# Layer 1's 32 own keys handled for four batches at a time: column tiles, row tiles, and two normalisations merged

## The chip, the cores and the metric

The kernel runs on one core of one Trainium2 chip. The metric is the device time of one execution in microseconds; the median of several runs is compared. Engines are named as the profile names them: PE (TensorE, with PEld for its weight loads), DVE (VectorE), ACT (ScalarE), POOL (GpSimd) and SP (SyncE, which issues most transfers).

## What is computed

Two layers of a latent transformer over 8 batches of 32 latent tokens of width 128 and a context of 8 x 512 tokens. Each layer is a cross attention to the context, a self attention (in layer 1 a linear form with scans), and eight experts of which two count. The part that the change touches is layer 1's cross attention, cut here:

```python
x = x + _L1_xattn_ref(ctx_1024, _layernorm(x, axis=-1), mask_BxS2_bk0, ...)

def _L1_xattn_ref(x, latents, mask, Wq, Wkv, Wout, bout, g_media, b_media, g_latent, b_latent):
    # DIM_HEAD = 64, NUM_HEADS = 16, B, F, Q = 8, 512, 32
    xn = layer_norm(x, g_media, b_media)
    ln = layer_norm(latents, g_latent, b_latent)
    q = (ln @ Wq).reshape(B, Q, NUM_HEADS, DIM_HEAD).transpose(0, 2, 1, 3) * scale
    kv_input = jnp.concatenate([xn, ln], axis=1)
    k, v = jnp.split(kv_input @ Wkv, 2, axis=-1)          # 512 context keys + 32 own keys
    sim = jnp.einsum('bhqd,bhfd->bhqf', q, k)
    sim = jnp.where(full_mask[:, None, None, :], max_neg, sim)   # own keys are never masked
    alphas = jax.nn.softmax(sim, axis=-1)
    out = jnp.einsum('bhqf,bhfv->bhqv', alphas, v)
    return out.transpose(0, 2, 1, 3).reshape(B, Q, HIDDEN) @ Wout + bout
```

The latents are normalised twice: once plainly (`_layernorm`), once with a gain and a shift (`g_latent`, `b_latent`).

## The kernel before

All is float32. The 256 latent tokens are two tiles of 128 rows (`t` = 0, 1), each with four batches (`BT`). Everything that follows a tile's tokens runs as a chain for that tile; tile 1 is one stage behind tile 0, so that layer 1's attention of tile 0 runs beside the end of layer 0 of tile 1.

The order of the work is written out by hand, one table for each of PE, ACT, DVE and POOL (`PE_ORDER` and so on). A word such as `scores1.2.3` is a block: kind, then its numbers (batch or tile, then group or chunk). The same kind may stand in DVE's or in ACT's table, and that decides which of the two does the copy. Every engine takes its blocks strictly in order and waits by semaphores. PE's results go through a ring of seven PSUM banks (`RING`): block number n takes bank n mod 7 and waits until block n − 7 has been copied. An eighth bank, `acc`, takes the value products.

Layer 1's keys and values are never formed. The queries are multiplied by the key weights (`q1`, then `qk`), after which scores are products with the normalised context itself (`xnT`) and with the normalised latents (`latT`); the values come back through `oT1` and `out1`. The blocks of one batch `b` are:

- `lat1.b`: the scores against the 32 own keys, 4 products of 128x32 on PE (one per group of four heads); DVE takes their minimum of the negated scores (`nlat`) and writes them negated behind the 512 others (`big[..., S:]`).
- `scores1.b.g`: the 512 context scores of group g; DVE adds the mask and folds the row's extreme into `nmax`, then ACT takes the exponential over 544 columns.
- `norm1.b`: DVE takes the reciprocal, POOL scales the four groups (`normalise`).
- `p1T.b.c`: PE transposes chunk c of the weights for the four groups; c = 0 to 3 are context, c = 4 the own 32 columns.
- `av1.b.c`: the value products into `acc`; c = 4 is the product with the own rows, on 32 rows of PE's array. `yT.b` copies `acc` out.

`qk.t.n` is four products on 64 rows of the array, for odd or even heads. `ln.3.t`, `ln.4.t` and `lat.t` on DVE, with a power on POOL after each `ln`, make the two normalisations: statistics, power, normalise into `xln`, statistics of `xln`, power, normalise into `lat`, gain, shift. `lat.t` on PE is the transpose that starts a tile's attention.

The other names: `prep`, `scores0`, `p0T`, `av0` are layer 0's cross attention; `weight.*` are transposes of weight matrices; `dproj` to `dout` are layer 0's self attention; `hid0`, `act0`, `y0` its experts (nine, chained through DVE, ACT, POOL and PE); `lin`, `linout`, `hid1`, `y1` belong to layer 1; `cnorm` on POOL normalises the context.

A product in float32 is two instructions on PE in the profile, a transpose is one.

Of the kernel before, what the change touches and what calls it, by code (L numbers as in the profile page):

```python
# [42 lines left out]
start prep.0.0 prep.0.1 prep.0.2 prep.1.0 scores0.0.0 prep.1.1 scores0.0.1 bcast.0 scores0.0.2 scores0.0.3 bcast.1  # L43
prep.1.2 prep.2.0 weight.w13T.0 weight.w13T.1 scores0.1.0 scores0.1.1 scores0.1.2 scores0.1.3 p0T.0.0 p0T.0.1
weight.w13T.2 prep.2.1 p0T.0.2 prep.2.2 weight.w13T.3 prep.3.0 av0.0.0 av0.0.1 av0.0.2 rows weight.m12.0
weight.w13T.4 p0T.0.3 weight.w13T.5 p0T.1.0 prep.3.1 p0T.1.1 av0.0.3 av0.1.0 av0.1.1 weight.wkT.0 p0T.1.2 prep.3.2
prep.4.0 weight.wkT.1 weight.w13T.6 weight.w2T.0 p0T.1.3 weight.w13T.7 weight.w2T.1 prep.4.1 prep.4.2 weight.w11T.0
prep.5.0 scores0.2.0 scores0.2.1 scores0.2.2 scores0.2.3 scores0.3.0 scores0.3.1 scores0.3.2 scores0.3.3 prep.5.1
weight.w11T.1 weight.w11T.2 p0T.2.0 p0T.2.1 av0.1.2 av0.1.3 p0T.2.2 weight.w2T.2 prep.5.2 p0T.2.3 prep.6.0
weight.w11T.3 weight.w13T.8 av0.2.0 av0.2.1 av0.2.2 av0.2.3 weight.w11T.4 p0T.3.0 p0T.3.1 weight.w11T.5 p0T.3.2  # L50
prep.6.1 prep.6.2 p0T.3.3 prep.7.0 scores0.4.0 scores0.4.1 scores0.4.2 scores0.4.3 scores0.5.0 scores0.5.1
scores0.5.2 scores0.5.3 av0.3.0 sums0.0 weight.w11T.6 p0T.4.0 p0T.4.1 av0.3.1 av0.3.2 spread0.0 av0.3.3
weight.w11T.7 weight.w12T.0 prep.7.1 weight.woT.0 out0.0 p0T.4.2 p0T.4.3 weight.w12T.1 prep.7.2 av0.4.0 av0.4.1
xT.1.0 scores0.6.0 scores0.6.1 scores0.6.2 scores0.6.3 dproj.0 dval.0 weight.w12T.2 dscore.0 lam_rows p0T.5.0
p0T.5.1 p0T.5.2 p0T.5.3 p0T.6.0 p0T.6.1 av0.4.2 av0.4.3 av0.5.0 av0.5.1 scores0.7.0 scores0.7.1 scores0.7.2
scores0.7.3 daT.0 p0T.6.2 av0.5.2 dpv.0 av0.5.3 av0.6.0 av0.6.1 av0.6.2 xnT.0 p0T.6.3 p0T.7.0 weight.w12T.3 p0T.7.1
p0T.7.2 doT.0 weight.w12T.4 weight.g.0 dout.0 av0.6.3 sums0.1 av0.7.0 av0.7.1 p0T.7.3 xT.2.0 gate0.0 hid0.0.0
hid0.0.1 weight.w12T.5 hid0.0.2 spread0.1 av0.7.2 av0.7.3 xnT.1 hid0.0.3 weight.w12T.6 cwT0.0 hid0.0.4 out0.1
hid0.0.5 y0.0.0 hid0.0.6 y0.0.1 hid0.0.7 xT.1.1 y0.0.2 y0.0.3 hid0.0.8 y0.0.4 dproj.1 y0.0.5 y0.0.6 y0.0.7 dval.1
y0.0.8 dscore.1 lat.0 weight.w12T.7 q1.0.0 q1.0.1 qk.0.0 qk.0.1 qk.0.2 qk.0.3 lat1.0 scores1.0.0 scores1.0.1  # L60
scores1.0.2 scores1.0.3 lat1.1 scores1.1.0 scores1.1.1 scores1.1.2 daT.1 xnT.2 xnT.3 scores1.1.3 p1T.0.0 p1T.0.1
p1T.0.2 p1T.0.3 p1T.0.4 dpv.1 lat1.2 av1.0.0 scores1.2.0 av1.0.1 p1T.1.0 p1T.1.1 scores1.2.1 av1.0.2 scores1.2.2
av1.0.3 scores1.2.3 doT.1 p1T.1.2 p1T.1.3 lat1.3 p1T.1.4 av1.0.4 dout.1 scores1.3.0 av1.1.0 scores1.3.1 xnT.4
scores1.3.2 xT.2.1 scores1.3.3 hid0.1.0 hid0.1.1 gate0.1 p1T.2.0 av1.1.1 hid0.1.2 av1.1.2 p1T.2.1 cwT0.1 hid0.1.3
hid0.1.4 av1.1.3 p1T.2.2 y0.1.0 av1.1.4 hid0.1.5 y0.1.1 p1T.2.3 hid0.1.6 hid0.1.7 p1T.2.4 y0.1.2 y0.1.3 av1.2.0
hid0.1.8 p1T.3.0 av1.2.1 y0.1.4 y0.1.5 p1T.3.1 av1.2.2 p1T.3.2 av1.2.3 p1T.3.3 y0.1.6 y0.1.7 av1.2.4 p1T.3.4 y0.1.8
av1.3.0 av1.3.1 av1.3.2 av1.3.3 av1.3.4 lat.1 xnT.5 q1.1.0 q1.1.1 qk.1.0 qk.1.1 qk.1.2 qk.1.3 oT1.0.0 oT1.0.1 lat1.4
scores1.4.0 scores1.4.1 lat1.5 scores1.4.2 scores1.4.3 scores1.5.0 out1.0 scores1.5.1 scores1.5.2 xnT.6 scores1.5.3
p1T.4.0 p1T.4.1 p1T.4.2 p1T.4.3 lat1.6 p1T.4.4 av1.4.0 scores1.6.0 scores1.6.1 av1.4.1 p1T.5.0 xT.5.0 p1T.5.1 xnT.7
scores1.6.2 av1.4.2 av1.4.3 p1T.5.2 p1T.5.3 av1.4.4 lin.0 p1T.5.4 lat1.7 scores1.6.3 scores1.7.0 linout.0 av1.5.0  # L70
scores1.7.1 scores1.7.2 scores1.7.3 xT.6.0 av1.5.1 av1.5.2 gate1.0 hid1.0.0 p1T.6.0 p1T.6.1 p1T.6.2 p1T.6.3 av1.5.3
av1.5.4 p1T.6.4 hid1.0.1 av1.6.0 av1.6.1 p1T.7.0 av1.6.2 av1.6.3 p1T.7.1 p1T.7.2 p1T.7.3 p1T.7.4 av1.6.4 y1.0.0
# [1677 lines left out]
```

## Time and profile before

| | us |
|---|---|
| median of 3 runs | 299.5 (298.97 to 300.48) |
| profiled execution, whole time | 297.7 |
| its span, first to last instruction | 296.0 |
| PE busy | 269.1 (91%) |
| DVE busy | 208.0 (70%) |
| ACT busy | 141.9 (48%) |
| POOL busy | 97.4 (33%) |

Busy is the time in which an engine has an instruction in work. Instructions of PE overlap, so the time that one really takes of PE is read from start to start. Time lines give start, duration, engine, line and tiles (output, then inputs), the shape and the count of instructions merged in the row; in brackets stands the idle time ahead of the row and who ended it. The names are those of the memory that a tile lies in, so `wraw`, `k0T` and `ctxT` stand for several views: layer 1's `qk` lies in `k0T` for tile 0 and in `wraw` for tile 1, `xnT` lies in `ctxT`, `yT` in `v`, `q1T` in `oT`.

### The profile page before, as it was taken

How to read it: one execution, taken by the hardware profiler on the slowest of the kernel's cores; microseconds unless marked ns; L12 is line 12 of the kernel's file. 1: busy time of each engine (PE TensorE's matmuls, PEld its weight loads, DVE VectorE, ACT ScalarE, POOL GpSimd, SP SyncE). 2: the span in 40 equal slices, each digit the busy share in tenths (PEclk: the TensorE clock that was granted, in tenths of full speed). 3: DMA queues.
4: the chain of work that ended last, by engine and by line, in shares of the span. 5: the costliest groups of instructions: out<-in, count | busy, mean ns of one | idle time of the engine just before them, and what ended most of it. 6: DMA issues, size and time to landing. Idle time of an engine off the chain costs nothing.

```text
span 296.0 us, 5954 instructions
## 1 busy us (share of the span) xinstructions
PE 269.1 (91%) x2067; PEld 198.1 (67%) x2067; DVE 208.0 (70%) x617; ACT 141.9 (48%) x370; POOL 97.4 (33%) x164
## 2 busy tenths in 40 slices
...
GB/s 182 352 281 101 328 151 72 109 36 103 19 24 2 39 0 2 1 0 2 0 2 0 2 2 0 0 2 1 2 0 0 1 2 0 2 0 3 9 0 11
DMA packets 15092, 13.65 MB, mean 46 GB/s; under 512 B 1910, under 2 KB 12632, under 8 KB 14936
## 3 DMA queue, kind: packets, MB, share of 16 engines
...
q8 instruction: 17, 0.28, 0.4%
q14 instruction: 11, 0.09, 0.1%
q10 hardware_dynamic: 22, 0.00, 0.0%
...
## 4 chain that ended last, share of the span: by engine, by line
PE 59%; DVE 16%; SPq 9%; issue 6%; ACT 5%; DMA 2%; POOL 2%; DVEq 0%; ACTq 0%; POOLq 0%
PE banks L1293 47%; PE banks L1298 12%; SPq L467 9%; ACT big L730 3%; DMA wkv<-in_L_xattn_Wkv 2%; DVE x_sb L1196 2%; DVE tmp L1207 1%; DVE tmp L1217 1%; POOL big L631 1%; DVE xln L885 1%; POOL rstd L552 1%; DVE nmax L998 1%; DVE kblk L1058 1%; ACT k0T L666 1%; DVE tmp L1211 1%
## 5 line engine op out<-in xcount | busy, mean ns | idle before, releaser
L1298 PE MATMUL banks<-ident,big 128*128 128x128 f32 (+1 forms) x288 | 39.9, 276 | 0.9 <-DVE sc L1123 0.6
L1298 PEld LDWEIGHTS banks<-ident,big 128*128 128x128 f32 (+1 forms) x288 | 32.2, 137 | 11.9 <-issue 9.9
L631 POOL TENSOR_SCALAR big<-big,rinv 128x544 f32<-128x544 f32 x32 | 22.6, 727 | 49.0 <-DVE rinv L993 49.0
L730 ACT ACTIVATE big<-big,nmax 128x544 f32<-128x544 f32 x32 | 23.8, 746 | 30.3 <-DVE nmax L1017 30.2
L552 POOL TENSOR_TENSOR rstd<-rstd,minus_half 128x1 f32<-128x1 f32 (+2 forms) x21 | 15.5, 738 | 64.9 <-DVE rstd L882 62.2
L666 ACT ACTIVATE pT<-banks 128x512 f32<-128x512 f32 (+2 forms) x48 | 26.5, 578 | 19.1 <-PE banks L1298 17.6
L1293 PE MATMUL banks<-pT,ctx_sb 128*128 128x512 f32 x64 | 31.4, 597 | 0.3 <-DVE v L1047 0.3
L1017 DVE CUSTOM_DVE_ANT_0 big<-banks,negmask,nlat 128x512 f32<-128x512 f32 x32 | 23.5, 747 | 7.3 <-PE banks L1293 6.7
L730 ACT ACTIVATE big<-banks,nmax 128x512 f32<-128x512 f32 x32 | 21.7, 689 | 6.3 <-DVE nmax L998 6.3
L872 DVE COPY pT<-banks 128x512 f32<-128x512 f32 (+1 forms) x26 | 17.5, 684 | 8.2 <-PE banks L1298 7.7
L998 DVE TENSOR_REDUCE nmax<-banks 128x1 f32<-128x512 f32 x32 | 20.0, 680 | 1.8 <-PE banks L1293 1.8
L1293 PEld LDWEIGHTS banks<-xT,w13T 128*128 128x128 f32 x144 | 17.5, 192 | 2.6 <-issue 1.1
L1293 PE MATMUL banks<-xT,w13T 128*128 128x128 f32 x144 | 19.0, 278 | 0.0
L845 ACT ACTIVATE hid<-banks,cols 128x128 f32<-128x128 f32 x44 | 12.5, 368 | 11.6 <-PE banks L1293 11.6
L1293 PE MATMUL banks<-w12T,hid 128*128 128x128 f32 x128 | 16.9, 277 | 0.7 <-ACT cwT L666 0.4
L1293 PE MATMUL banks<-k0T,qblk 32*128 32x512 f32 x64 | 14.7, 629 | 2.5 <-ACT big L730 1.6
L1293 PE MATMUL banks<-xT,w11T 128*128 128x128 f32 x128 | 16.9, 279 | 0.0
L1293 PEld LDWEIGHTS banks<-w12T,hid 128*128 128x128 f32 x128 | 15.4, 192 | 1.9 <-issue 0.8
L1293 PEld LDWEIGHTS banks<-pT,ctx_sb 128*128 128x128 f32 x64 | 11.0, 191 | 8.4 <-issue 8.1
L1293 PEld LDWEIGHTS banks<-xT,w11T 128*128 128x128 f32 x128 | 15.3, 192 | 1.1 <-issue 0.9
L641 POOL TENSOR_SCALAR tmp<-tmp 128x128 f32<-128x128 f32 x18 | 6.1, 337 | 30.2 <-DVE tmp L1209 30.0
L1293 PE MATMUL banks<-ctxT,k0T 128*128 128x512 f32 x32 | 15.7, 598 | 0.0
...
## 6 DMA issues: line engine op xcount, KB each, us to landing
...
```

Of the source, the lines that this page charges most:

```text
L467: sp.dma_start(dst, src).then_inc(loaded, 16)
L552: return nc.gpsimd.tensor_tensor(dst, src, minus_half[:, 0:src.shape[1]], ALU.pow)
L631: nc.gpsimd.tensor_scalar(t, t, rinv[:, k:k + 1], 1.0, ALU.mult, ALU.mult).then_inc(p_ready, 1)
L641: nc.gpsimd.tensor_scalar(tmp[:, k % 2, 1, :], tmp[:, k % 2, 1, :], 7.0, -7.0, ALU.min, ALU.max).then_inc(l_ready, 1)
L666: copied(nc.scalar.activation(dst, src, ACT.Copy), key)
L730: return nc.scalar.activation(dst, src, ACT.Exp, bias=nmax[:, k:k + 1], scale=scale, accum_out=rsum[:, k:k + 1])
L845: ins = nc.scalar.activation(hid[:, e % 2, k, :], bank(key)[:, P * k:P * k + P], ACT.Relu, bias=cols[:, 22 + KH * e + k:23 + KH * e + k])
L872: copied(nc.vector.tensor_copy(dst, src), key)
L998: nc.vector.tensor_reduce(nmax[:, k:k + 1], bank(("scores0", b, g)), AX, ALU.max, negate=True).then_inc(s_max, 1)
L1017: copied(nc.vector.tensor_tensor_reduce(out=big[:, (b % 2) * G + g, 0:S], in0=bank(key), in1=negmask[:, b, :], scale=-1.0, scalar=nlat[:, ...
L1293: return nc.tensor.matmul(dst, lhsT, rhs, start=start, stop=stop, tile_position=at)
L1298: return nc.tensor.transpose(dst, src, ident[0:k, 0:k])
```

## The change

1. **Own scores per tile.** `lat1` on PE goes. `ownT.t` makes the scores of a tile's own keys the other way round: for each of the four batches one product with that batch's 32 latents as the stationary side, on a column tile of 32 of the array, against 512 query columns; all four fill one bank. One copy to `ownT`, then `ownS.t` transposes it back in four pieces, a copy negates it (`ownS`), and DVE takes all 16 minima at once (`nlat.t`). POOL copies a batch's part behind the 512 others (`lat1.b`, now a block of POOL).
2. **Own values per tile.** POOL scales a batch's own weights into a small tile of their own first (`ownP`), then the four groups without them. `p1T.b.4` is one transpose instead of four. `own.t` is 16 products on row tiles of 32, four groups side by side, into four banks; DVE adds the four banks to `yT` (`own.t`). SP brings the latents into the layout that this needs (`latr`, 16 small transfers a tile). POOL clears the last batch's part of `yT` (`yz.t`), and `yT` of that batch adds instead of copying. `av1.b.4` goes.
3. **Queries.** `qkp.t.a` issues the products of `qk.t.2a` and `qk.t.2a+1` in turn, so that the two halves of the array alternate.
4. **One normalisation.** `ln.4` goes. The variance that the second would find follows from the first's, and `ln.3` computes the power's argument for both (`variance(..., twice)`).
5. **Order.** All four tables are written anew, layer 0 included.

```diff
-                return nc.vector.tensor_scalar(rstd[:, at:at + len(srcs)], mv[:, at:at + len(srcs), 1], LN_EPS, None, ALU.add)
+                dst, var = rstd[:, at:at + len(srcs)], mv[:, at:at + len(srcs), 1]
+                if twice:
+                    return nc.vector.tensor_scalar(dst, var, 1.0 + LN_EPS, LN_EPS * LN_EPS, ALU.mult, ALU.add)
+                return nc.vector.tensor_scalar(dst, var, LN_EPS, None, ALU.add)
...
-                step(normalised(lat[:, t, :], xln[:, t, :], 34 + t))
+                step(normalised(lat[:, t, :], x_sb[:, t, :], 34 + t))
...
+            for t in range(NT):
+                if t:
+                    wait_filled(sp, ("own", t - 1, G - 1))
+                else:
+                    wait_filled(sp, ("scores0", B - 1, G - 1))
+                sp.wait_ge(ln_done, done_nth["lat", t])
+                for b in range(BT):
+                    for g in range(G):
+                        load(latr[Q * g:Q * g + Q, b, :], lat[Q * b:Q * b + Q, t, :], latr_copied)
...
+                nc.gpsimd.tensor_tensor(ownP[:, b % 2], big[:, (b % 2) * G:(b % 2) * G + G, S:], broadcast(rinv[:, k:k + G], 2, Q), ALU.mult).then_inc(p_ready, 1)
                 for g in range(G):
-                    t, k = big[:, (b % 2) * G + g, :], tile1(b, g)
+                    t, k = big[:, (b % 2) * G + g, 0:S], tile1(b, g)
                     nc.gpsimd.tensor_scalar(t, t, rinv[:, k:k + 1], 1.0, ALU.mult, ALU.mult).then_inc(p_ready, 1)
...
+                nc.gpsimd.tensor_scalar(big[:, (b % 2) * G:(b % 2) * G + G, S:], ownS[t][:, :, r:r + Q], 1.0, 1.0, ALU.mult, ALU.mult).then_inc(own_in, 1)
...
+                nc.gpsimd.memset(yT[:, :, P - Q:], 0.0).then_inc(yz_ready, 1)
...
                 wait_copied(act, ("scores1", b, g))
+                if g == 0:
+                    act.wait_ge(own_in, b + 1)
...
+                nc.vector.tensor_reduce(nlat[:, t].rearrange("p g b -> p (g b)"), ownS[t].rearrange("p g (b k) -> p (g b) k", b=BT), AX, ALU.min).then_inc(nlat_ready, 1)
...
+            def own_(t):
+                dve.wait_ge(acc_read, BT * t + BT - 1)
+                dve.wait_ge(yz_ready, t + 1)
+                for g in range(G):
+                    key = ("own", t, g)
+                    wait_filled(dve, key)
+                    y = yT[:, HG * g:HG * g + HG, :].rearrange("p j (b q) -> p j b q", b=BT)
+                    copied(nc.vector.tensor_tensor(y, bank(key).rearrange("p (b j q) -> p j b q", b=BT, j=HG), y, ALU.add), key)
...
+            def ownT_(t):
+                for b in range(BT):
+                    c = P * t + Q * b
+                    ins = mm(bank(key)[Q * b:Q * b + Q, :], latT[:, c:c + Q], qk[t][:, b].rearrange("p h q -> p (h q)"), at=(0, Q * b))
...
+            def own_(t):
+                for b in range(BT):
+                    wait_copied(pe, ("p1T", BT * t + b, C))
+                pe.wait_ge(latr_copied, 16 * BT * G * (t + 1))
+                for g in range(G):
+                    wait_bank_free(pe, ("own", t, g))
+                for b in range(BT):
+                    for g in range(G):
+                        r = slice(Q * g, Q * g + Q)
+                        ins = mm(bank(("own", t, g))[:, P * b:P * b + P], latr[r, b, :], pT[r, C, P * b:P * b + P], at=(Q * g, 0))
```

What the new tables move is shown at three places. In the rows stand line, operation, output and inputs, output shape, and how many follow each other.

PE around layer 0's self attention scores of tile 0 (`kblk,qdT`); `wraw` are weight transposes, `ws` its projections, `woT,uu` a weight product. Before:

```order
L1298 MATMUL banks<-ident,wraw 128x128 x8
L1293 MATMUL banks<-ctxT,w0T 128x512
L1298 MATMUL banks<-ident,w12T 128x128
L1293 MATMUL banks<-w0T,kblk 128x128
L1298 MATMUL banks<-ident,big 128x128 x8
L1298 MATMUL banks<-ident,wraw 128x128 x4
L1293 MATMUL banks<-w0T,ctxT 128x128 x4
L1293 MATMUL banks<-pT,v 32x128 x8
L1298 MATMUL banks<-ident,xln 128x128
L1293 MATMUL banks<-k0T,qblk 128x512 x4
L1293 MATMUL banks<-xT,ws 128x128 x4
L1293 MATMUL banks<-ws,sc 128x256 x4
```

Now:

```order
L1394 MATMUL banks<-xT,ws 128x128 x4
L1394 MATMUL banks<-ws,sc 128x256 x4
L1394 MATMUL banks<-w0T,ctxT 128x128 x4
L1394 MATMUL banks<-kblk,qdT 32x128 x32
L1394 MATMUL banks<-woT,uu 65x128
L1399 MATMUL banks<-ident,wraw 128x128 x8
L1399 MATMUL banks<-ident,big 128x128 x8
L1399 MATMUL banks<-ident,wraw 128x128 x4
L1399 MATMUL banks<-ident,big 128x128 x4
L1399 MATMUL banks<-ident,wraw 128x128 x4
L1394 MATMUL banks<-pT,v 32x128 x12
```

Weight transposes that stood ahead of these products now stand behind them, between them and what waits for their softmax.

PE at the start of tile 0's attention, from the transpose of the latents (`ident,lat`) on; `latT,wq` is `q1`, `oT,wkT` is `qk` or `qkp`, `ctxT,k0T` is `scores1`. Before:

```order
L1298 MATMUL banks<-ident,lat 128x128
L1298 MATMUL banks<-ident,wraw 128x128 x4
L1293 MATMUL banks<-latT,wq 128x128 x8
L1293 MATMUL banks<-oT,wkT 128x128 x16
L1293 MATMUL banks<-latT,k0T 128x32 x4
L1293 MATMUL banks<-ctxT,k0T 128x512 x4
L1293 MATMUL banks<-latT,k0T 128x32 x4
L1293 MATMUL banks<-ctxT,k0T 128x512 x3
```

Now:

```order
L1399 MATMUL banks<-ident,lat 128x128
L1394 MATMUL banks<-latT,wq 128x128 x8
L1394 MATMUL banks<-oT,wkT 128x128 x16
L1394 MATMUL banks<-ctxT,k0T 128x512
L1394 MATMUL banks<-k0T,latT 32x512 x4
L1394 MATMUL banks<-ctxT,k0T 128x512
L1399 MATMUL banks<-ident,qblk 128x128 x4
L1394 MATMUL banks<-ctxT,k0T 128x512 x3
```

The own scores of a batch (`latT,k0T`, twice here) are replaced by `ownT` (`k0T,latT`) and `ownS` (`ident,qblk`), with context scores between the two.

DVE around `lat.1`, the start of tile 1's attention. Before:

```order
L885 TENSOR_SCALAR lat<-xln,mv,rstd 128x128
L1230 TENSOR_TENSOR lat<-lat,bcast 128x128
L1231 TENSOR_TENSOR lat<-lat,bcast 128x128
L1047 COPY v<-banks 128x16x32
L872 COPY ctxT<-banks 128x512
L1042 TENSOR_SCALAR oT<-banks 128x512
L872 COPY wraw<-banks 128x4x4x32 x3
L1006 TENSOR_REDUCE nlat<-banks 128x4
L1007 TENSOR_SCALAR big<-banks 128x4x32
```

Now:

```order
L955 TENSOR_SCALAR lat<-x_sb,mv,rstd 128x128
L1331 TENSOR_TENSOR lat<-lat,bcast 128x128
L1332 TENSOR_TENSOR lat<-lat,bcast 128x128
L1152 TENSOR_TENSOR v<-banks,v 128x512 x4
L938 COPY pT<-banks 128x512
L1129 TENSOR_SCALAR oT<-banks 128x512
L1140 TENSOR_TENSOR v<-banks,v 128x16x32
L938 COPY wraw<-banks 128x4x4x32 x3
L938 COPY qblk<-banks 128x512
L1074 TENSOR_REDUCE nlat<-sc 128x16
```

The four additions of `own.0` (`v<-banks,v`, x4) stand right behind the latents, a `p1T` of the last batch and its `yT` after them, and the minima of all four batches are one reduction.

## Rows read from the trace of the kernel before

**Rows 1.** Busy us of each engine by stretch: PE, PEld, DVE, ACT, POOL, clock, DMA.

```profile
0.00:131.00 131.00, 109.32 (x1053) 82.69 (x1053) 103.79 (x301) 67.92 (x171) 61.67 (x111) 0.98 0.32 102
131.00:200.00 69.00, 66.82 (x387) 45.72 (x387) 50.65 (x152) 38.02 (x97) 22.29 (x33) 0.96 0.00 1
200.00:296.00 96.00, 92.91 (x628) 69.70 (x627) 53.53 (x165) 35.93 (x102) 13.40 (x20) 1.00 0.01 2
...
100.00:123.00 23.00, 18.70 (x172) 16.04 (x170) 20.13 (x75) 11.17 (x38) 5.48 (x14) 1.00 0.01 2
131.00:140.00 9.00, 7.78 (x54) 7.40 (x54) 8.23 (x17) 5.17 (x10) 0.00 (x0) 0.71 0.01 2
140.00:172.00 32.00, 31.94 (x182) 19.96 (x183) 20.74 (x58) 17.74 (x42) 13.57 (x16) 1.00 0.00 1
```

**Rows 2.** PE's time line, two rows with a wait ahead of them.

```profile
34.86 0.63 PE L1298 MATMUL banks<-ident,wkv 128*128 128x128 f32 x4 [1.62 <-DMA wkv<-in_L_xattn_Wkv]
...
131.02 0.47 PE L1298 MATMUL banks<-ident,lat 128*128 128x128 f32 x1 [3.30 <-DVE lat L1231]
```

**Rows 3.** DVE's time line, the two normalisations of tile 0's latents.

```profile
128.22 0.35 DVE L885 TENSOR_SCALAR xln<-x_sb,mv,rstd 128x128 f32<-128x128 f32 x1 [0.67 <-POOL rstd L552]
...
129.96 0.35 DVE L885 TENSOR_SCALAR lat<-xln,mv,rstd 128x128 f32<-128x128 f32 x1 [0.66 <-POOL rstd L552]
```

**Rows 4.** PE's time line between 230 and 234.

```profile
230.05 1.12 PE L1293 MATMUL banks<-pT,lat 32*128 32x512 f32 x2
231.10 0.65 PE L1293 MATMUL banks<-xT,m 128*64 128x128 f32 x4
...
232.02 0.61 PE L1298 MATMUL banks<-ident,big 128*32 128x128 f32 x4
232.47 0.98 PE L1293 MATMUL banks<-latT,wraw 128*128 128x32 f32 x8
233.28 1.96 PE L1293 MATMUL banks<-ctxT,wraw 128*128 128x512 f32 x4
```

**Rows 5.** PE's time line at five places: packed products, lone products.

```profile
53.47 1.08 PE L1293 MATMUL banks<-pT,v 128*32 128x128 f32 x32
54.48 0.66 PE L1298 MATMUL banks<-ident,wraw 128*128 128x128 f32 x4
...
75.15 1.14 PE L1293 MATMUL banks<-k0T,qblk 32*128 32x512 f32 x8
...
202.78 2.82 PE L1293 MATMUL banks<-oT,wkT 64*128 64x128 f32 x32
205.52 1.97 PE L1293 MATMUL banks<-v,wkv 128*64 128x128 f32 x32
207.42 1.08 PE L1293 MATMUL banks<-latT,wraw 128*128 128x32 f32 x8
...
213.60 1.95 PE L1293 MATMUL banks<-wout,oT 128*128 128x128 f32 x16
215.39 1.88 PE L1293 MATMUL banks<-ctxT,wraw 128*128 128x512 f32 x4
217.11 0.60 PE L1298 MATMUL banks<-ident,ctx_sb 128*128 128x128 f32 x4
```

**Rows 6.** Groups of DVE's instructions by form: line, count, busy us, mean ns, idle before.

```profile
L872 DVE COPY pT<-banks 128x512 f32<-128x512 f32 x24 | 16.2, 685 | 7.3 <-PE banks L1298 6.8 <-PE banks L1293 0.4
...
L1265 DVE TENSOR_SCALAR hid<-banks,cols 128x128 f32<-128x128 f32 x20 | 5.6, 344 | 5.3 <-PE banks L1293 5.2
...
L1006 DVE TENSOR_REDUCE nlat<-banks 128x4 f32<-128x128 f32 x8 | 2.3, 288 | 4.6 <-PE banks L1293 2.9 <-PE banks L1298 1.6
...
L1007 DVE TENSOR_SCALAR big<-banks 128x128 f32<-128x128 f32 x8 | 2.2, 280 | 0.0
...
L1058 DVE TENSOR_TENSOR kblk<-banks,oT 128x512 f32<-128x512 f32 x2 | 2.2, 1092 | 0.0
```

**Rows 7.** The same for POOL, a pass over 128x128.

```profile
L641 POOL TENSOR_SCALAR tmp<-tmp 128x128 f32<-128x128 f32 x18 | 6.1, 337 | 30.2 <-DVE tmp L1209 30.0
```

More of the change, by code:

```diff
@@ L32 @@
 LN_EPS = 1e-5
+LN_NTH = {1: 1, 2: 2, 3: 3, 5: 4, 6: 5}
 RING = 7
@@ L42 @@
 PE_ORDER = """
[L43 to L72, printed above, removed]
@@ new lines @@
+av1.2.0 p1T.2.3 av1.2.1 p1T.3.4 y0.1.4 y0.1.5 av1.2.2 p1T.3.0 av1.2.3 y0.1.6 p1T.3.1 y0.1.7 p1T.3.2 y0.1.8 own.0
+p1T.3.3 av1.3.0 lat.1 av1.3.1 q1.1.0 q1.1.1 av1.3.2 av1.3.3 qkp.1.0 qkp.1.1 oT1.0.0 oT1.0.1 ownT.1 scores1.4.0
+ownS.1 scores1.4.1 xnT.5 scores1.4.2 scores1.4.3 out1.0 xnT.6 scores1.5.0 scores1.5.1 scores1.5.2 scores1.5.3
+p1T.4.4 xnT.7 p1T.4.0 p1T.4.1 scores1.6.0 p1T.4.2 p1T.4.3 xT.5.0 av1.4.0 lin.0 scores1.6.1 av1.4.1 p1T.5.4
+scores1.6.2 p1T.5.0 p1T.5.1 scores1.6.3 linout.0 p1T.5.2 p1T.5.3 scores1.7.0 av1.4.2 av1.4.3 scores1.7.1 scores1.7.2
```

332 lines of the change are left out of this document (212 added, 120 removed).

## The prediction

> **What bounds the kernel now.** I read the busy time by stretches first, because the shares of the whole span mix stages with different limits. I cut at the two places where PE takes a tile's normalised latents (`lat.0` near 131 us, `lat.1` near 200 us). Stretch A, up to 131, is layer 0, the other weights and tile 0's first experts: PE works 109.32 of 131 us and DVE 103.79, so neither is full and chains of waits decide [rows 1]. Stretch B, 131 to 200, holds layer 1's attention of tile 0 beside tile 1's layer 0 tail: PE is busy 66.82 of 69 us, DVE 50.65. Stretch C, 200 to 296, holds tile 1's attention and all that follows: PE 92.91 of 96, DVE 53.53 [rows 1]. In B and C PE is the bound, so PE time taken out there counts in full, until another engine is late. The next fullest is DVE. The highest share that DVE holds in the stretches I list is 20.13 of 23 us, or 0.875, between 100 and 123; between 140 and 172 it is 20.74 of 32, or 0.648 [rows 1].
>
> Then I looked at PE's waits in A. It stands 1.62 us for the transfer of `wkv`, and 3.30 us for `lat.0` [rows 2]. The second wait is the double normalisation: `lat` starts at 129.96, the first normalisation started at 128.22 [rows 3].
>
> **The merged norms.** The second statistics, the second power on POOL and one pass over the tile fall away: 129.96 − 128.22 = **1.74 us** on the chain for which PE stands. At tile 0 it counts in full, since 3.30 us are waited there. At tile 1 PE had other work, so I count nothing beyond DVE's part, 1.74 less the 0.66 in which DVE waits for POOL, 1.08 us [rows 3].
>
> **PE work taken out of B and C.** One stretch of PE's time line shows all three parts for a batch [rows 4]. I take starts, since durations overlap. The value product with the own keys runs from 230.05 to 231.10: 1.05 us. The transposes of the own 32 columns run from 232.02 to 232.47: 0.45. The scores against the own keys run from 232.47 to 233.28: 0.81. Together 2.31 us a batch, four batches a tile: **9.24 us a tile**.
>
> **PE work put in, per tile.** No row shows these products, so I bound each by packed and by lone rows [rows 5]. A lone instruction on 512 columns takes 1.72/4 = 0.43 us (215.39 to 217.11), on 128 columns 1.79/16 = 0.112 (213.60 to 215.39). Packed in four column tiles, 32 instructions on 128 columns take 54.48 − 53.47 = 1.01 us, or 0.032 each: 3.5 times as fast. Packed in four row tiles, 8 on 512 columns take 1.14, where lone ones take 3.44: 3.0 times.
> `ownT` is 8 instructions on 512 columns in four column tiles: 3.44/3.5 = 0.98 us, from 0.86 (four at once) to 3.44 (none at once). I take 0.98, the column row being its own form. `ownS` is 4 transposes, 0.45. The four `p1T.b.4` of a tile are now one transpose each instead of four: 0.45. `own` is 32 instructions on 128 columns in four row tiles: 3.58/3.0 = 1.19, from 0.90 to 3.58; I take 1.19. Sum **3.07 us a tile**, from 2.66 to 7.92.
> `qkp` issues the same 32 instructions, the two halves of the array in turn. Now they take 205.52 − 202.78 = 2.74 us; 32 instructions that alternate between two column halves take 207.42 − 205.52 = 1.90 [rows 5]. I take this row: −0.84 a tile, from 0 to −0.96 (0.112 × 16 = 1.79 left).
> Net on PE: 9.24 − 3.07 + 0.84 = **7.0 us less a tile**.
>
> A rule that bears on this: the Trainium skill, TensorEngine Tiling (Array Packing), "Key Properties", says that a change of tiling mode drains the engine. Here the lone 32-row product takes 1.05 us, two lone 128-row instructions 0.86, so the trace agrees with some 0.19 a change; the packed rows I use begin with such a change already, so the sum stays as it is.
>
> **Stretch B.** PE would fall to 66.82 − 7.0 = 59.8. Two further moves: `w12T.7` leaves (4 transposes, 0.45) and `av1.3.1` to `av1.3.3` now stand behind `lat.1` (6 instructions on 512 columns, 2.6, which go to C). PE: 56.8 us. DVE moves the other way. Out go four times `lat1` (0.29 and 0.28, of which some 0.08 overlaps, so 0.48 and 1.9 in all [rows 6]) and tile 1's second norm (1.08). In come one `nlat` and nine whole copies that ACT made before (four `p1T`, two `qk`, `q1.0.0`, `daT.1`, one `yT`), each like the copy of 128x512 at 0.69, and one small `p1T` at 0.28 [rows 6]: 10 × 0.69 + 0.28 = 7.2. DVE: 50.65 − 3.0 + 7.2 = 54.9. So **PE needs 56.8 and DVE 54.9**: both are near full and neither can be. I let DVE reach its best share, 0.875, and get 62.7 us: **−6.3** against 69. The bounds are PE's own 56.8 (−12.2) and DVE at B's share of now, 50.65/69 = 0.734 (74.8, +5.8). I take the former share because the stretch that shows it has the same expert chain on DVE beside attention.
>
> **Stretch C.** PE: 7.0 less, 2.6 more from B: **−4.4**. DVE gains both `own` additions (they stand behind `lat.1` even for tile 0): 8 × 0.69 = 5.5, or 8 × 1.09 = 8.7 if they run like the strided addition [rows 6]; five `hid1` (5.6/20 = 0.28 an instruction, four each: 5.6 [rows 6]); fewer `lat1`, and some copies either way. That makes some 63 of 91.6 us, 0.69, below 0.875: PE stays the bound. The four `own` banks of seven wait for DVE; PE meets them again four jobs later, behind `lat.1`, for which DVE must be through anyway.
>
> **Other engines.** POOL gains a copy and a product of 128x128 a batch. At 0.337 us, the nearest row [rows 7], that is 5.4 us for eight batches, beside 22 busy of 69 in B: covered, but about 0.4 us stand ahead of each batch's own normalisation, and `p1T.b.0` waits for five results instead of four; two batches are in work at once, which covers it. ACT's first exponential of a batch now waits for POOL's copy too, which is made a batch ahead. SP gets 32 small transfers behind all weight loads; behind them in its queue stands only the output. They have tens of microseconds until `own`: no cost. If a transfer were late, PE would stand at `own`, and DVE's additions with it.
>
> **Stretch A.** All tables are written anew. The diff shows what it means for PE: seven weight transposes (`w11T.4` to `w12T.2`) now stand behind `dscore.0`, 28 × 0.112 = 3.1 us, three small blocks ahead of it (four transposes 0.45, two others about as much: 0.8), and `wkT.0` stands later, so that the 1.62 us for `wkv` should be covered. That is 3.9 us, the moved work filling waits of the chain (21.7 us of idle PE in A). DVE is at 0.79 there, and copies moved between the engines, so I take **−3.0**; the bounds are −5 (all, and a shorter clock dip) and +2 (a wait like the 1.62 taken on elsewhere). The clock: between 131 and 140 the granted clock is 0.71, between its two levels of 1.2 and 2.4 GHz, after the 3.30 us wait [rows 1, 2]. A shorter wait may save up to 0.29 × 7.8 = 2.3 us there; I do not count it.
>
> **Sum.** −1.74 − 3.0 − 6.3 − 4.4 = −15.4 us. The profiled execution took 297.7 us, so 282.3; the median of the runs, 299.5, is 1.8 above it. **Forecast 284.1 us**, chance 0.56 (281 to 288).
>
> **Rivals.**
> *PE alone sets B* (0.12): the DVE order overlaps better than any stretch of now; B falls by 11 instead of 6.3: 279.4. For it: PE is at 0.97 in B. Against: DVE would be at 0.95.
> *DVE binds B harder* (0.18): at the share of stretch A, 103.79/131 = 0.79, B is 69.5, or +0.5, and the gain is 8.6: 290.9. The copies taken over from ACT stand in DVE's queue between the links of the expert chain (`hid0`, `act0`, `y0`).
> The Trainium skill, TensorEngine Tiling (Array Packing), "PSUM Bottleneck", warns of this: tiling speeds up TensorE but not the emptying of PSUM, which may then be the bound. Here `own` fills four banks in 1.2 us and DVE needs 4 × 0.69 for them; by the rule this rival's time is the result.
> *DVE's queue loses more than PE gives* (0.09): the same place, but every copy waits in order behind a PE product, as between 140 and 172 at a share of 0.648. Then B is 54.9/0.648 = 84.7, +15.7, and the whole 306.1. It turns from gain to loss where B is 9.1 us longer, at 78.1, a share of 54.9/78.1 = 0.70.
> *The tiles do not run side by side* (0.05): 7.92 and no gain in `qkp` make 5.7 us a tile more; in B it hides under DVE, in C it counts: 289.8. Against it stand both packed rows.
>
> **How the numbers follow.** The range takes in the forecast, most of the first rival, the lower three quarters of the second and the last: 279 to 293. Half a per cent is about what a measurement tells from no change. Faster 0.86; within it 0.05, the upper end of DVE binding harder; slower 0.09.
>
> **What would show it.** After: `lat` one power after its statistics, PE's wait for it near 1.6 us; `ownT` near 1 us and `own` near 1.2; from `lat.0` to `lat.1` some 63 us with DVE at 0.85 or more and PE at 0.9; from `lat.1` to the end some 91.6 with PE still full. I am wrong if the packed rows take 3 us, if DVE's share between the two latents stays under 0.75, or if A is longer.

## The result and the profile after

The changed kernel takes **284.3 us**, the median of 4 runs (281.1 to 285.8), beside 299.2 for the kernel before (4 runs, 297.5 to 300.5): ratio 0.944, 95% interval 0.937 to 0.950. The ratios leave out the profiled executions and runs more than 1.5% above the fastest of their kernel, the medians take in all runs, so 284.3/299.2 is 0.950. The profiled execution took 285.3, its span 283.3. Later, beside other kernels, the same program took 282.2 (6 runs, ratio 0.944, 0.938 to 0.949); its second trace, `again`, has a span of 280.8. The forecast of 284.1 held, but in part by luck: one of its terms failed, others were too small, and the errors cancelled.

The three stretches of both traces, cut as before at the transposes of `lat.0` and `lat.1`; columns as in [rows 1], the last two the share and the GB/s of DMA. First trace, then `again`:

```profile
0.00:131.88 131.88, 111.57 (x1057) 86.51 (x1057) 102.88 (x297) 68.78 (x172) 57.86 (x105) 0.94 0.33 101
131.88:192.72 60.84, 57.41 (x369) 39.14 (x370) 51.94 (x152) 31.31 (x87) 26.40 (x46) 0.95 0.02 6
192.72:283.30 90.58, 87.60 (x625) 65.49 (x625) 61.18 (x186) 31.60 (x85) 16.57 (x30) 1.00 0.02 6
```

```profile
0.00:129.49 129.49, 109.54 (x1057) 83.58 (x1057) 102.78 (x297) 68.86 (x172) 58.05 (x105) 0.97 0.34 103
129.49:190.19 60.70, 57.23 (x369) 38.97 (x370) 51.92 (x152) 31.36 (x87) 26.48 (x46) 0.96 0.02 6
190.19:280.80 90.61, 87.60 (x625) 65.49 (x625) 61.17 (x186) 31.62 (x85) 16.61 (x30) 1.00 0.02 6
```

| stretch | before | predicted | first trace | `again` |
|---|---|---|---|---|
| A, to `lat.0` | 131.0 | 126.3 (norms −1.74, order −3.0) | 131.9 | 129.5 |
| B, `lat.0` to `lat.1` | 69.1 | 62.7 | 60.8 | 60.7 |
| C, to the end | 95.9 | 91.6 | 90.6 | 90.6 |

B and C agree to 0.14 us between the executions. Nearly all of the spread lies in A, where the mean clock is 0.94 in one and 0.97 in the other.

The new PE work in the first trace (PE's time line; it answers [rows 4, 5]): `ownT` of both tiles, `own`, `qkp.1`, each with the row behind it:

```profile
140.22 1.06 PE L1394 MATMUL banks<-k0T,latT 128*32 128x512 f32 x8
141.21 1.12 PE L1394 MATMUL banks<-ctxT,k0T 128*128 128x512 f32 x2
...
189.14 1.17 PE L1394 MATMUL banks<-pT,qblk 32*128 32x128 f32 x32
190.24 0.66 PE L1399 MATMUL banks<-ident,big 128*128 128x128 f32 x4
...
197.34 2.06 PE L1394 MATMUL banks<-oT,wkT 64*128 64x128 f32 x32
199.33 1.97 PE L1394 MATMUL banks<-v,wkv 128*64 128x128 f32 x32
201.23 1.07 PE L1394 MATMUL banks<-wraw,latT 128*32 128x512 f32 x8
202.22 1.12 PE L1394 MATMUL banks<-ctxT,wraw 128*128 128x512 f32 x2
```

From start to start `ownT` takes 0.99 us, `own` 1.10 and `qkp` 1.99: the tiles of the array do run side by side.

Two waits of PE in A, and DVE's and POOL's rows ahead of the second (they answer [rows 2] and [rows 3]; first trace, time lines of PE, DVE, POOL):

```profile
38.59 1.03 PE L1399 MATMUL banks<-ident,wraw 128*128 128x128 f32 x4 [2.48 <-DMA wraw<-in_L_ffn_w]
...
131.88 0.47 PE L1399 MATMUL banks<-ident,lat 128*128 128x128 f32 x1 [2.61 <-DVE lat L1332]
```

```profile
128.53 0.29 DVE L944 BATCH_NORM_STATS2 stats<-x_sb 128x6 f32<-128x128 f32 x1
...
129.90 1.28 DVE L955 TENSOR_SCALAR lat<-x_sb,mv,rstd 128x128 f32<-128x128 f32 x1 [0.68 <-POOL rstd L578]
```

```profile
129.84 1.26 POOL L642 TENSOR_TENSOR ctx_sb<-ctx_sb,bcast 128x512 f32<-128x512 f32 x1
```

One power follows the statistics, as the change says. But the one pass over the tile takes 1.28 us, where [rows 3] has 0.35, and the wait for `wkv` has become a longer one for the transfer of `w11T.0`.

### The profile page after: what moved, and what is told of

Same layout as the page of the kernel before. It is cut to its first block, busy times and chain, and to the rows that moved or that the text cites. A ratio compares the mean times of both kernels' runs of the same rounds, so it can differ in the third digit from the quotient of the medians.

```text
span 283.3 us, 6000 instructions
## 1 busy us (share of the span) xinstructions
PE 256.6 (91%) x2051; PEld 191.1 (67%) x2051; DVE 216.0 (76%) x633; ACT 131.7 (46%) x344; POOL 100.8 (36%) x180
## 4 chain that ended last, share of the span: by engine, by line
PE 53%; DVE 21%; SPq 10%; issue 7%; POOL 4%; DMA 3%; ACT 2%; DVEq 0%; ACTq 0%; POOLq 0%
PE banks L1394 42%; PE banks L1399 11%; SPq L484 10%; DMA wraw<-in_L_ffn_w 3%; DVE big L1086 2%; DVE x_sb L1297 1%; DVE tmp L1308 1%; DVE pT L938 1%; DVE hid L1366 1%; POOL small L578 1%; DVE sc L1244 1%; POOL big L659 1%; DVE small L1240 1%; ACT big L776 1%; POOL rstd L578 1%
## 5 line engine op out<-in xcount | busy, mean ns | idle before, releaser
L1399 PE MATMUL banks<-ident,big 128*128 128x128 f32 x256 | 36.8, 280 | 0.1
L1399 PEld LDWEIGHTS banks<-ident,big 128*128 128x128 f32 x256 | 30.7, 146 | 7.7 <-issue 6.5
L578 POOL TENSOR_TENSOR rstd<-rstd,minus_half 128x1 f32<-128x1 f32 (+2 forms) x19 | 14.4, 761 | 59.3 <-DVE rstd L952 49.6
L712 ACT ACTIVATE pT<-banks 128x512 f32<-128x512 f32 (+2 forms) x42 | 22.9, 548 | 22.6 <-PE banks L1399 13.3
L938 DVE COPY pT<-banks 128x512 f32<-128x512 f32 (+1 forms) x32 | 20.0, 634 | 6.5 <-PE banks L1399 6.5
L659 POOL TENSOR_SCALAR big<-big,rinv 128x512 f32<-128x512 f32 x32 | 21.7, 696 | 0.0
L1394 PE MATMUL banks<-ctxT,wraw 128*128 128x512 f32 x32 | 15.8, 599 | 0.0
L1399 PE MATMUL banks<-ident,wraw 128*128 128x128 f32 x64 | 10.5, 304 | 5.4 <-DMA wraw<-in_L_ffn_w 2.5
L578 POOL TENSOR_TENSOR small<-small,minus_half 128x16 f32<-128x16 f32 x2 | 5.8, 2915 | 25.8 <-DVE small L1253 25.8
L1394 PE MATMUL banks<-k0T,qblk 32*128 32x512 f32 x64 | 13.5, 650 | 1.5 <-ACT big L776 0.8
```

The source lines that it names most:

```text
L578: return nc.gpsimd.tensor_tensor(dst, src, minus_half[:, 0:src.shape[1]], ALU.pow)
L659: nc.gpsimd.tensor_scalar(t, t, rinv[:, k:k + 1], 1.0, ALU.mult, ALU.mult).then_inc(p_ready, 1)
L712: copied(nc.scalar.activation(dst, src, ACT.Copy), key)
L938: copied(nc.vector.tensor_copy(dst, src), key)
L1394: return nc.tensor.matmul(dst, lhsT, rhs, start=start, stop=stop, tile_position=at)
L1399: return nc.tensor.transpose(dst, src, ident[0:k, 0:k])
```

## The experiments

Each median is that of six runs, each ratio is to the kernel before in the same session: the first four kernels of the table ran side by side, then the next four, then the last four. `again` is the measure for the others; where the session is another, the ratios compare better than the medians. The same program, unchanged, has medians of 284.3 and 282.2, so a difference of under some 2 us says little by itself. The clock is the mean of the six runs' granted clocks.

| kernel | median us | ratio, interval | clock |
|---|---|---|---|
| `again` | 282.2 | 0.944 (0.938 to 0.949) | 0.976 |
| `two_norms` | 288.5 | 0.967 (0.962 to 0.972) | 0.965 |
| `serial` | 289.4 | 0.964 (0.957 to 0.971) | 0.965 |
| `old_front` | 282.8 | 0.945 (0.940 to 0.949) | 0.982 |
| `dve_double` | 285.7 | 0.956 (0.952 to 0.961) | 0.975 |
| `pe_double` | 287.3 | 0.962 (0.956 to 0.968) | 0.973 |
| `pool_aside` | 281.7 | 0.945 (0.940 to 0.950) | 0.978 |
| `fill` | 282.1 | 0.945 (0.940 to 0.950) | 0.990 |
| `chain_first` | 284.1 | 0.952 (0.948 to 0.956) | 0.970 |
| `act_copies` | 282.5 | 0.946 (0.942 to 0.950) | 0.975 |
| `all_three` | 282.1 | 0.945 (0.942 to 0.949) | 0.975 |
| `all_fill` | 280.0 | 0.938 (0.933 to 0.942) | 0.989 |

**`again`.** No edit.

> The changed kernel itself, unchanged, to have its time and a second trace on the chip of these runs. Theory (the stretch up to the transpose of lat.0 did not get shorter because PE's clock fell more often in it than before): where the mean granted clock is above the 0.964 of the first trace, the stretch is shorter than 131.9 us by about as much as the span is; 282 to 285 us in all. Rival (the new order of layer 0 is that long by its chains alone): up to lat.0 131 to 132.5 us whatever the clock shows.

The higher clock went with a shorter A: 0.976 for the run, 129.5 us to `lat.0`. Six traces (both of the changed kernel, `serial`, `dve_double`, `pe_double`, `act_copies`) hold the same program up to `lat.0`. They reach it between 127.7 and 131.9 us, at 129.6 in the mean. PE's wait for `w11T.0` was between 0.5 and 2.5 us in them. The two shortest A (127.7 and 127.8) have the shortest of these waits (0.49 and 0.97) and the highest clocks (0.982 and 0.979); which of the two makes A shorter is not shown. So A, as one trace shows it, is uncertain by 2 us either way, and a gain there is read from landmark to landmark.

**`two_norms`.**

```diff
-ln.3.0 lat.0
+ln.3.0 ln.4.0 lat.0
```

(in DVE's and POOL's tables, for tile 1 too; `ln.4` and its two steps as they were)

> The second normalisation of the latents put back (ln.4, its power and its pass), nothing else. Theory (at tile 0 the merged form gained 0.8 us and not 1.74, since its one pass over the tile took 1.28 us beside a POOL addition, and at tile 1 about 1.7 us, since PE stood 0.96 us for lat.1): 1.5 to 2.6 us slower than the changed kernel. Rival (the prediction: 1.74 at tile 0 and nothing at tile 1): 1.7 us slower, all of it ahead of lat.0. If PE's wait for lat.0 hides in the clock's dip behind it: under 0.8 us slower.

It is slower by 6.4 us in the medians, more than any theory gave. The trace shows where for the greater part. From `dout.0` to `lat.0` it takes 129.54 − 97.42 = 32.12 us, in `again` 129.49 − 99.12 = 30.37: +1.75, the prediction's term. B is 62.02 (+1.3), since PE now stands 2.71 us for `lat.1`, in `again` 0.97. C is 92.24 (+1.6), since behind that wait the clock falls. PE's time line, first `again`, then `two_norms`, and behind them windows of `two_norms` on PE alone (busy, clock, DMA share, GB/s):

```profile
190.19 0.33 PE L1399 MATMUL banks<-ident,lat 128*128 128x128 f32 x1 [0.97 <-DVE lat L1332]
...
191.56 0.40 PE L1402 MATMUL banks<-ident,lat 128*128 128x128 f32 x1 [2.71 <-DVE lat L1335]
```

```profile
188.00:192.00 4.00, 1.29 (x4) 0.96 0.01 2
192.00:196.00 4.00, 4.00 (x18) 0.61 0.09 21
196.00:200.00 4.00, 4.00 (x41) 1.00 0.12 29
```

That is 4.7 us. The rest stands in no trace: the mean clock of the six runs is lower (0.965 against 0.976), but the traced execution is the fastest of them, at 0.976, so it does not show where. The merged norms are worth more than 1.74: they also keep tile 1's wait short.

**`serial`.**

```diff
-for b in range(BT):
-    for g in range(G):
+for g in range(G):
+    for b in range(BT):
```

(in `own_` of PE; in `qkp` likewise, the half outside and the four products inside)

> The same products in another sequence: own runs its 16 products group by group, so that four in a row stand on the same row tile; qkp runs one half of the array and then the other. Theory (the tiles run side by side only where neighbours in the sequence stand on different tiles): own takes about 3.6 us instead of 1.2, qkp 2.7 instead of 1.9 to 2.1; 3.2 us more PE time a tile, in stretches that PE fills, so 4.5 to 6.5 us slower. Rival (the array takes what is ready, whatever the sequence): own stays at 1.2 us, the time within 0.5. Rival (DVE and not PE sets the stretch from lat.0 to lat.1): own takes 3.6 us but only the second tile counts, 2 to 3.5 us slower.

PE's time line: `own.0` and the row behind it, `qkp.1` and the row behind it.

```profile
188.62 3.01 PE L1394 MATMUL banks<-pT,qblk 32*128 32x128 f32 x32
191.55 0.69 PE L1399 MATMUL banks<-ident,big 128*128 128x128 f32 x2
...
198.88 2.82 PE L1394 MATMUL banks<-oT,wkT 64*128 64x128 f32 x32
201.63 1.97 PE L1394 MATMUL banks<-v,wkv 128*64 128x128 f32 x32
```

`own` takes 2.93 us instead of 1.10, `qkp` 2.75 instead of 1.99: 2.6 us more a tile. B is 63.5 (+2.8) and C 93.0 (+2.4). So the gain of the packing hangs on the sequence, and in these traces PE's time at these places counts in full, in B as in C. The medians differ by 7.3 us, the ratios by some 6; what goes beyond B and C I did not trace.

**`old_front`.** The four tables up to `lat.0` as before the change, from there as changed.

> Layer 0's part of the four tables, up to lat.0, as it stood before the change; layer 1's part and the merged norms as changed. Theory (the new order of layer 0 loses on tile 0's chain from its first normalisation to dout what it gained ahead of it): up to lat.0 some 129.5 to 130.5 us, 1 to 2.5 us faster than the changed kernel. Rival (the new order is worth the 3.0 us of the prediction, and the first trace showed it in a bad execution): up to lat.0 132 or more, 1.5 to 3 us slower than the changed kernel.

`lat.0` came at 128.28, earlier than the 129.6 of the mean, and the whole time is the same. PE's time lines behind `lat.0`, first `old_front`, then `again`:

```profile
128.28 0.33 PE L1399 MATMUL banks<-ident,lat 128*128 128x128 f32 x1 [0.98 <-DVE lat L1332]
128.98 3.15 PE L1394 MATMUL banks<-latT,wq 128*128 128x128 f32 x16 [0.37 <-ACT latT L712]
132.74 3.79 PE L1394 MATMUL banks<-oT,wkT 64*128 64x128 f32 x32 [0.61 <-DVE sc L1224]
136.46 1.15 PE L1394 MATMUL banks<-ctxT,k0T 128*128 128x512 f32 x2
```

```profile
129.49 0.48 PE L1399 MATMUL banks<-ident,lat 128*128 128x128 f32 x1 [2.61 <-DVE lat L1332]
130.34 3.78 PE L1394 MATMUL banks<-latT,wq 128*128 128x128 f32 x16 [0.37 <-ACT latT L712]
134.05 2.44 PE L1394 MATMUL banks<-oT,wkT 64*128 64x128 f32 x32
136.53 1.10 PE L1394 MATMUL banks<-ctxT,k0T 128*128 128x512 f32 x2
```

The 1.2 us by which `lat.0` came earlier are gone at the first `scores1` (136.46 against 136.53), in `qk` at PE's lower clock. Windows of `old_front`, then of `again`, with the columns of [rows 1]:

```profile
132.00:136.00 4.00, 3.39 (x31) 3.29 (x32) 2.99 (x6) 2.23 (x4) 0.00 (x0) 0.50 0.11 25
...
132.00:136.00 4.00, 4.00 (x38) 3.78 (x39) 3.83 (x8) 1.44 (x3) 0.00 (x0) 0.64 0.10 23
```

Neither theory held: the new order of layer 0 is worth nothing that can be measured. It gains ahead of the first normalisation (`xT.1.0` at 69.1 us in the mean of the six, 74.2 here) and gives it back by `dout.0` (99.2 in the mean, 98.7 here).

**`dve_double`** and **`pe_double`** add work of known length to B.

```diff
+nc.vector.tensor_reduce(extra[:, C * b + c:C * b + c + 1], bank(key), AX, ALU.max)
 copy_job(key, pT[:, c, :], bank(key))
```

```diff
-for g in range(G):
-    ins = tr(...)
+for _ in range(2 if b < BT and c < 3 else 1):
+    for g in range(G):
+        ins = tr(...)
```

> Every context p1T copy that DVE makes for tile 0 (eight, seven of them ahead of lat.1) gets a reduction of the same bank ahead of it, 0.69 us each: 4.8 us more DVE work between lat.0 and lat.1, 0.7 behind. Theory (PE bounds this stretch at 0.94, DVE at 0.86 has some 8 us of slack spread over it): the stretch grows by 1 to 2.5 us. Rival (the prediction's step: DVE sets the stretch by a share that it cannot pass): it grows by 4.8/0.86 = 5.6 us. Rival (DVE has slack enough): under 0.7 us.

> The transposes of p1T.b.0 to p1T.b.2 of tile 0 are issued twice, 48 more at 0.109: 5.2 us more PE work between lat.0 and lat.1, none behind. Theory (PE bounds the stretch): it grows by 4.5 to 5.2 us. Rival (DVE's queue bounds it, PE's work hides behind DVE's): it grows by under 2.5 us.

B with 4.8 us more on DVE, then with 5.2 more on PE:

```profile
127.81:190.95 63.14, 58.48 (x369) 38.76 (x369) 55.73 (x159) 31.65 (x87) 26.44 (x46) 0.96 0.02 5
...
130.06:194.10 64.04, 62.23 (x418) 44.51 (x418) 51.71 (x152) 31.07 (x87) 26.46 (x46) 0.95 0.02 6
```

B grows by 2.4 us for 4.8 on DVE, a half, and by 3.3 for 5.2 on PE, under two thirds. DVE's share rises to 55.73/63.14 = 0.88, about the 0.875 that the prediction took for its best; had that share been a bound, B would have grown by 5.6. So in these traces neither "PE bounds B" (my theory for `pe_double`) nor "DVE bounds B by its share" (the prediction's step) describes it: each of the two counts for a part. The medians grow by more than B, 3.5 and 5.2 us against `again`, while C is unchanged in both traces (90.6). For PE, 5.2 would be the whole of the added work, so the two thirds rest on one trace of B, and the rest of the growth is open.

**`pool_aside`.**

```diff
-ln.3.0 cnorm.6.2 cnorm.7.0 lat1.0 lat1.1
+ln.3.0 lat1.0 cnorm.6.2 cnorm.7.0 lat1.1
```

> On POOL, cnorm.6.2 and cnorm.7.0 stand behind lat1.0 instead of right behind the power for lat.0. Theory (the pass lat<-x_sb took 1.28 us instead of 0.35 because DVE waited for POOL's addition that had begun 0.06 us earlier): the pass takes 0.35 us again, and from the statistics to the transpose of lat.0 it is 0.93 us shorter; whether the whole time follows depends on the clock's dip behind the wait: 0 to 1.2 us faster than the changed kernel. Rival (the pass is slow for a reason of its own, its source x_sb say): still 1.28 us, no change.

DVE's time line, the pass for `lat.0`:

```profile
126.94 0.35 DVE L955 TENSOR_SCALAR lat<-x_sb,mv,rstd 128x128 f32<-128x128 f32 x1 [0.68 <-POOL rstd L578]
```

0.35 us again: DVE had stood for POOL's addition. The Trainium skill, SBUF — State Buffer, "Who interferes with whom", says that a VectorE instruction in a mode that uses both pairs of ports, which a `tensor_scalar` can enter, and a GpSimd instruction exclude each other: the one that issues first holds the shared pair to its end, and the other waits. The first trace agrees: POOL began 0.06 us earlier, and DVE's pass ended 0.08 us after POOL's. Whether this pass runs in such a mode no run here shows. From the statistics to the transpose 2.43 us are left of 3.36, and PE's wait for `lat.0` falls from 2.61 to 1.68. The whole time did not follow (281.7 against 282.2, same ratio). In the trace, `dout.0` to `lat.0` takes 30.26 us against 30.37 in `again`, since the statistics came 0.82 us later behind `dout.0`, ahead of anything that this edit moves; that execution does not show the gain as a whole.

**`fill`.**

```diff
 wait_bank_free(pe, key)
+for _ in range({("lat", 0): 18, ("xT", 1, 0): 12}.get(key, 0)):
+    tr(bank(key)[:, 0:P], ident[:])
 pe.wait_ge(ln_done, done)
```

(12 for `daT.0` likewise)

> PE transposes the identity into the bank that it is about to use, while it would stand: 18 times ahead of the transpose of lat.0, 12 times ahead of xT.1.0 and of daT.0 (0.11 us each). Nothing else. Theory (each of these waits is followed by PE at its lower clock, for 5 us behind lat.0, some 4 behind xT.1.0, 2.5 behind daT.0, at twice the time an instruction): the clock stays up, the stretch behind lat.0 is 2 to 2.7 us shorter, the other two 0.5 to 1.5 each as far as PE is the link there; 2.5 to 5 us faster than the changed kernel in all. Rival (the clock falls at moments of its own, or the fall is due to the light work ahead of the wait): it falls all the same; no gain, or up to 1 us lost where a filler stands in the way.

The clock stayed at 1.00 through the whole profiled execution (0.98 to 1.00 in the six runs), so the filling does keep it up. But B is 60.36 us, hardly shorter than 60.70. PE's time line:

```profile
124.40 2.19 PE L1399 MATMUL banks<-ident 128*128 128x128 f32 x18
127.10 0.33 PE L1399 MATMUL banks<-ident,lat 128*128 128x128 f32 x1 [0.52 <-DVE lat L1332]
127.80 2.05 PE L1394 MATMUL banks<-latT,wq 128*128 128x128 f32 x16 [0.37 <-ACT latT L712]
131.14 2.06 PE L1394 MATMUL banks<-oT,wkT 64*128 64x128 f32 x32 [1.29 <-DVE oT L1129]
133.97 1.10 PE L1394 MATMUL banks<-ctxT,k0T 128*128 128x512 f32 x2 [0.77 <-DVE k0T L938]
```

The products that took 3.78 and 2.44 us now take 2.05 and 2.06, and PE stands for DVE's copies instead (`oT` is `q1`, `k0T` is `qk`). Behind `lat.0` DVE works without a gap; the lower clock was hidden behind it.

**`chain_first`.** On PE:

```diff
-p0T.1.3 weight.w11T.0 av0.0.3 ... scores0.3.3 prep.5.1
+p0T.1.3 av0.0.3 ... scores0.3.3 weight.w11T.0 prep.5.1
-daT.0 weight.w12T.0 weight.w12T.1 p0T.6.0 av0.5.2 dpv.0
+daT.0 dpv.0 weight.w12T.0 weight.w12T.1 p0T.6.0 av0.5.2
```

(the blocks that belong to them move likewise in ACT's and DVE's tables)

> Order alone, in layer 0: the transpose of w11T.0 stands behind scores0.3.3 instead of ahead of av0.0.3; dpv.0 stands right behind daT.0 on PE, ahead of two weight transposes and a p0T, with its helpers on ACT and DVE likewise. Theory (the new order of layer 0 lost what it gained at these two places): PE's wait of 1.0 to 2.5 us for the transfer of w11T.0 and the lower clock behind it go, and daT.0 to dpv.0 falls from 2.4 to 3.8 us to about 1.7; up to lat.0 1.5 to 4 us shorter, the whole 1 to 3 us faster than the changed kernel. Rival (DVE and ACT are late next, as the softmax of scores0 behind that transfer): both waits only change their place; within 0.7 us.

It is slower by 1.9 us in the medians (the intervals just overlap), so my theory fell. The first move did what it should: PE no longer waits for `w11T.0`. The loss stands behind `daT.0`. PE's time line there, with a row of DVE's last, first `chain_first`, then `again`:

```profile
89.03 1.06 PE L1394 MATMUL banks<-vblk,kblk 128*32 128x64 f32 x32 [1.74 <-DVE kblk L938]
90.02 1.97 PE L1399 MATMUL banks<-ident,wraw 128*128 128x128 f32 x8
...
93.03 0.66 PE L1399 MATMUL banks<-ident,big 128*128 128x128 f32 x4
...
98.92 0.38 PE L1399 MATMUL banks<-ident,vblk 128*128 128x128 f32 x2
...
94.80 0.36 DVE L1258 TENSOR_TENSOR vblk<-banks,small 128x256 f32<-128x256 f32 x1
```

```profile
88.97 1.04 PE L1399 MATMUL banks<-ident,wraw 128*128 128x128 f32 x8
...
90.87 0.65 PE L1394 MATMUL banks<-vblk,kblk 128*32 128x64 f32 x32
...
98.26 0.38 PE L1399 MATMUL banks<-ident,vblk 128*128 128x128 f32 x2
...
96.86 0.42 DVE L1258 TENSOR_TENSOR vblk<-banks,small 128x256 f32<-128x256 f32 x1 [2.88 <-POOL small L578]
```

`dpv.0` (`vblk,kblk`) stands 2.40 us behind `daT.0` as in `again`: what kept it was DVE's copy of `daT`, and the weight transposes and two small blocks had filled that wait with 1.90 us of work (88.97 to 90.87). Without them PE stands 1.74 us, the clock falls to 0.64 between 88 and 92 us, and the same blocks, now behind `dpv.0`, take 3.01 (90.02 to 93.03). DVE's next link (`vblk`) is not late: 5.77 us behind `dpv.0`, in `again` 5.99. PE is: it reaches the transposes of it, `doT.0` (`ident,vblk`), 4.12 us behind that link, in `again` 1.40. `dout.0` comes 10.75 us behind `dpv.0`, in `again` 8.25.

**`act_copies`.** `q1.0.0`, `qk.0.0` and `qk.0.3` move from DVE's table to ACT's, as they stood before the change.

> Three of the copies that the change moved from ACT to DVE go back to ACT: q1.0.0, qk.0.0, qk.0.3, 0.68 us each, all within 9 us behind lat.0, where DVE works without a gap and ACT 4 of 13 us. Theory (behind lat.0 DVE is the bound until the scores of the first batch, PE only after): 1.2 to 2.0 us shorter from lat.0 to lat.1, the whole as much faster. Rival (PE at its lower clock sets these 9 us, DVE's copies fit beside it): within 0.4 us; then filling PE's wait should pay once they are gone.

B is 60.98 us: no gain. DVE is relieved (12.7 of the first 15.5 us, in `again` 14.7), but PE at a clock of 0.81 needs these 15.5 us as well (14.2 busy).

**`all_three`** is `chain_first`, `pool_aside` and `act_copies` together, **`all_fill`** the same with the filling.

> The three edits of order together: w11T.0 and dpv.0 as in chain_first, POOL's context passes as in pool_aside, the three copies as in act_copies. Theory (they lie at different places of one chain): their gains add up, 3 to 6 us faster than the changed kernel, 276 to 279 us. Rival (one chain of tile 1, or the clock, takes them back as it did with the order of before): under 2 us.

> The same, with PE's three waits filled as in fill. Theory (with DVE relieved behind lat.0, PE at its lower clock is the bound there): 1 to 2.5 us faster than without the filling. Rival (DVE is still the bound): within 0.5 us of it, at a higher granted clock.

`all_three` gains nothing as a whole; it holds `chain_first`'s edit, which alone cost 1.9. The filling on top of it is worth 2.1 us in the medians, where it was worth 0.0 alone. B in `all_three`, then in `all_fill`:

```profile
129.96:190.03 60.07, 56.36 (x369) 38.47 (x369) 50.24 (x149) 32.90 (x90) 28.03 (x47) 0.97 0.02 6
...
131.05:190.15 59.10, 55.05 (x372) 37.01 (x370) 50.09 (x149) 32.96 (x90) 28.11 (x47) 1.00 0.02 6
```

From `lat.0` to the first `scores1` it takes 7.04 us in `again`, 7.66 in `act_copies`, 6.87 in `fill`, 6.80 in `all_three` and 5.16 in `all_fill`, one trace each. So behind `lat.0` DVE's work and PE's slow work are about equally long. Taking away either gives next to nothing, taking away both 1 to 2 us. Of the 2.1 us in the medians B shows 1.0. The two traced executions took the same time (282.4 and 282.5 us), as A was 1.1 longer in `all_fill`, and the other 1.1 of the medians stands in no trace. `all_fill` is the fastest kernel measured, 280.0 us; its interval still overlaps that of the changed kernel (282.2). It holds `chain_first`'s edit; without it, it wasn't run.

## Why the prediction was right, point by point

- **PE taken out and put in: right.** `ownT` 0.99 us (0.98 predicted), `own` 1.10 (1.19), `qkp` 1.99 (1.90), and `serial` shows that it is the tiles side by side. PE was busy 57.4 us in B (56.8 predicted) and 87.6 in C (88.5).
- **Stretch B: right in kind, too small.** −8.3 us instead of −6.3. The term that was mis-sized is DVE's work: 51.9 us instead of 54.9. The nine copies came over, but passes that had been long became short: `hid<-hid,tmp` 292 ns in the mean instead of 407 for nine of them, and a scaling of 128x16 0.17 us instead of 1.27. That is 2.1 us; another group, `tmp<-tmp`, became longer by 0.6. I did not show their cause, though `pool_aside` shows one such case. DVE's share came out at 0.85, near the 0.875 assumed, but such a share is not what sets B: under `dve_double` B grew by 2.4 us and not by 5.6, and in the traces each engine counts for a half to two thirds.
- **Merged norms: under-sized.** −1.74 was counted at tile 0 alone. By `two_norms` it is 1.75 there, 1.3 in B and 1.6 in C. "At tile 1 PE had other work" was the step that failed: it held of the kernel before, but once PE is 7 us shorter it stands 0.97 us for `lat.1`, and 2.71 with the second norm. In A 0.93 us of the gain was given back, as the new POOL order puts an addition beside the pass. So PE's wait for `lat.0` is 2.61 us and not the 1.6 that the prediction expected; without the addition beside it, it is 1.68 (`pool_aside`).
- **Order of A: failed.** −3.0 was predicted; `old_front` shows none. The step was that moved weight transposes fill waits of the chain. Some do (`chain_first`), but the moved work also stands in the chain: `xT.1.0` came 5.7 us earlier in the mean of the six traces, and the chain from there to `dout.0` grew from 24.8 us to 30.1. The transfer that PE waits for was only exchanged for another. How much of the growth is work ahead of a link and how much the lower clock I did not split; in `fill`, with the clock at 1.00, it took 28.6. A came out at −1.4 in the mean instead of −4.7, and in the first trace it was longer than before (131.9 against 131.0), which the prediction had named as a sign of being wrong.
- **Stretch C: right, a little small.** −5.3 instead of −4.4; DVE's share is 0.68, as forecast, and PE full: its busy time fell by the same 5.3. I did not trace the 0.9 beyond the forecast to a row.
- **The rivals.** B did not come to PE's own time (57.4), nor was DVE's queue a loss. The Trainium skill, TensorEngine Tiling (Array Packing), "PSUM Bottleneck", which the prediction cites, warns that emptying PSUM may become the bound. It did not show as such: the four additions of `own` took 2.48 us together, and DVE stood 1.19 us for PE soon after.

The sum held because B and C together gave 2.9 us more than predicted, and A 3.3 less (in the mean of the six). That these two cancel is luck. So is a part of the agreement with 284.3: the 1.8 us that the prediction added, for a median above the profiled execution, did not come again (285.3 profiled beside a median of 284.3, later 282.5 beside 282.2).
